# First pass of a four-layer graph network: the order of its steps on TensorE, ScalarE and VectorE

**Profile.** One profiled execution on the slowest core, in us unless ns is written; L12 is line 12 of the kernel. 1 busy time (PEld: TensorE's weight loads), 2 busy tenths in 40 slices (PEclk: granted clock), 3 DMA queues, 4 the chain that ended last, 5 costly groups with the idle time before them and its releaser, 6 DMA issues. The chain is left out here.

```text
span 2922.2 us, 61506 instructions
## 1 busy us (share of the span) xinstructions
PE 2287.9 (78%) x12592; PEld 1690.7 (58%) x12592; DVE 2067.2 (71%) x5247; ACT 1753.3 (60%) x6849; POOL 1700.4 (58%) x1751
## 2 busy tenths in 40 slices
PE   1588888888887575599960799997888868888886
PEld 1266666666665565465540577776666645565654
DVE  6699999999999688789988555553777743333333
ACT  0378888888887476655530466765777734434443
POOL 1266666666674777577731122224666637777776
PEclk9599999999999799799985799998999978888888
DMA  1067777777776677655530367775666632222221
GB/s 34 24 207 238 239 240 241 240 239 238 237 239 226 169 202 196 168 138 146 145 83 0 102 203 212 206 204 162 198 205 200 207 81 68 70 70 71 71 71 53
DMA packets 579218, 463.37 MB, mean 159 GB/s; under 512 B 103985, under 2 KB 469416, under 8 KB 579130
## 3 DMA queue, kind: packets, MB, share of 16 engines
q1 hardware_dynamic: 534792, 374.84, 41.9%
q0 software_dynamic: 43904, 87.26, 11.6%
q10 hardware_dynamic: 462, 0.60, 0.1%
HBM read 233.63 MB, written 231.21 MB: 159 GB/s over the span
## 5 line engine op out<-in xcount | busy, mean ns | idle before, releaser
L961 POOL DMA_INDIRECT dn_XS<-x,dn_ends x196 | 194.8, 994 | 236.5 <-PE dn_bank L1061 146.9
L839 POOL DMA_INDIRECT gi_XS<-tab,gi_src_now x196 | 207.0, 1056 | 102.2 <-issue 59.0
L821 POOL DMA_INDIRECT gc_XS<-tab,gc_src_now x196 | 202.4, 1033 | 102.1 <-PE gc_bank L758 60.7
L961 POOL DMA_INDIRECT dn_XD<-x,dn_ends x196 | 223.2, 1139 | 60.2 <-issue 60.2
L2048 POOL DMA_INDIRECT out<-gi_OUT,gi_now x196 | 209.9, 1071 | 59.7 <-issue 58.8
L1040 PE MATMUL dn_bank<-pair_mix,dn_YT 128*128 128x256 f32 x784 | 194.8, 391 | 49.5 <-DVE dn_YT L1142 49.1
L876 ACT ACTIVATE dn_sp_square<-dn_Y 128x128 f32<-128x128 f32 x784 | 230.0, 296 | 1.6 <-DVE dn_Y L1163 1.3
L821 POOL DMA_INDIRECT s_XS<-tab,s_src_now x196 | 190.9, 974 | 56.3 <-issue 45.1
L821 POOL DMA_INDIRECT ga_XS<-tab,ga_src_now x196 | 186.1, 950 | 63.8 <-issue 54.5
L856 DVE TENSOR_TENSOR_SCAN gi_AG<-same,gi_AG,gi_MS 128x512 f32<-128x512 f32 (+1 forms) x48 | 61.7, 1285 | 198.9 <-ACT gi_MS L2145 198.9
L1040 PEld LDWEIGHTS dn_bank<-pair_mix,dn_YT 128*128 128x128 f32 x784 | 141.4, 190 | 86.7 <-issue 40.8
(11 more groups left out here) (403 smaller groups left out, 7839.0 us busy)
## 6 DMA issues: line engine op xcount, KB each, us to landing
dn_X<-x SPq DMA_DIRECT2D x98, 256.0 KB
tab<-dn_X1R SPq DMA_DIRECT2D x98, 256.0 KB, 3.3
tab<-dn_H1R SPq DMA_DIRECT2D x98, 256.0 KB, 3.4
tab<-dn_X2R SPq DMA_DIRECT2D x98, 256.0 KB, 3.7
tab<-dn_X3R SPq DMA_DIRECT2D x98, 256.0 KB
x_own<-dn_XD SPq DMA_DIRECT2D x98, 128.0 KB
tab<-dn_HR SPq DMA_DIRECT2D x98, 128.0 KB
s_XD<-tab SPq DMA_DIRECT2D x49, 256.0 KB
```

Source lines behind the costliest of these rows:

```text
L821: pool.indirect_dma_start(self.bufs[b][:, j * T:(j + 1) * T], None, self.table, bass.IndirectOffsetOnAxis(ap=self.now[b][:, j:j + 1], axis ...
L839: pool.indirect_dma_start(self.bufs[b][:, j * T:(j + 1) * T], None, self.table, bass.IndirectOffsetOnAxis(ap=self.now[b][:, j:j + 1], axis ...
L961: pool.indirect_dma_start(buf[b][:, j * T:(j + 1) * T], None, x, bass.IndirectOffsetOnAxis(ap=ends[b][:, j, which:which + 1], axis=0)).the ...
```

**Old kernel.**

| what | value |
|---|---|
| median of 3 runs | 2931.38 us (2923.89 to 2931.63) |
| profiled execution: its time, its span | 2923.9 us, 2922.2 us |
| mean granted TensorE clock | 0.915 of full |
| busy share of the span: PE, DVE, ACT, POOL | 78%, 71%, 60%, 58% |

**Computes.**

```python
def _sage_conv(h, src, dst, Wl, bl, Wr, n_nodes):        # layer 0, twice
    msg = h[src]
    agg = jax.ops.segment_sum(msg, dst, num_segments=n_nodes)
    deg = jax.ops.segment_sum(jnp.ones((src.shape[0],), h.dtype), dst, num_segments=n_nodes)
    agg = agg / jnp.maximum(deg, 1.0)[:, None]
    return agg @ Wl + bl + h @ Wr
...
x = _layernorm(x + relu(_sage_conv(relu(_sage_conv(x, ...)), ...)))
x = _layernorm(x + _L1_gnn_ref(x, ...))   # attention: out = sum_r w_r * (alpha-weighted x @ W[r] + bias[r])
x = _layernorm(x + _L2_gnn_ref(x, ...))   # graph convolution: (norm-weighted sums) @ weight + bias
x = _layernorm(x + _L3_gnn_ref(x, ...))   # edge messages, then an MLP
```

**Patch.** The stage lists of the three engines are put in another order. On TensorE the mixed product moves from third to sixth place, behind h1 and the turned own rows. The own rows are turned into bank 5 instead of bank 6, so the waits that guard banks 5 and 6 change with them. On VectorE x1 and y2 get lag 3 instead of 2 and stand third and fourth; x2 and y3 stand side by side near the end, and taking h1 gets lag 2 instead of 3. On ScalarE relu of h2 comes first and the two later norms' squares move. No arithmetic and no transfer is added or removed.

```diff
--- before.py
+++ after.py
@@ -1048,12 +1048,12 @@
 
                 def mul_h1(g, h, b):
                     pe.wait_ge(xt, g + 1)
-                    clear(g, 1, (xdt, "e", 1, 1), (h2t, "n", 1, 0))
+                    clear(g, 1, (h2t, "n", 1, 0))
                     nc.tensor.matmul(B[6][:, :], k.wr1[:, :], XT[b][:, :], start=True, stop=True).then_inc(h1_mul, 1)
 
                 def mul_h2(g, h, b):
                     pe.wait_ge(h1t, g + 1)
-                    clear(g, 1, (xdt, "e", 1, 1), (h2t, "n", 1, 0))
+                    clear(g, 1, (h2t, "n", 1, 0))
                     nc.tensor.matmul(B[6][:, :], k.wr2[:, :], H1T[b][:, :], start=True, stop=True).then_inc(h2_mul, 1)
 
                 def turn_e(bank, buf, done):
@@ -1074,12 +1074,12 @@
 
                 def turn_d(g, h, b):
                     pe.wait_ge(own_arrived[b], (h + 1) * 32)
-                    clear(g, 1, (h2t, "n", 1, 0), (xdt, "e", 1, 0))
-                    turn_e(B[6], XD[b], d_turned)
+                    clear(g, 1, (joined, "e", 2, 0), (xdt, "e", 1, 0))
+                    turn_e(B[5], XD[b], d_turned)
 
                 def mul_a(g, h, b):
                     pe.wait_ge(summed, g + 1)
-                    clear(g, 2, (joined, "e", 2, 0))
+                    clear(g, 2, (xdt, "e", 1, 1), (joined, "e", 2, 0))
                     mul_e(B[5], AG[b], k.wl1[:, :], a_mul)
 
                 def mul_b(g, h, b):
@@ -1095,8 +1095,8 @@
                                                 k.rank_steps[:, :], start=True, stop=True)
                     last.then_inc(ranked, 1)
 
-                run(pe, ("e", 1, turn_d), ("n", 1, turn_x), ("n", 2, mul_mix), ("n", 2, turn_h1), ("e", 1, turn_s),
-                    ("n", 1, mul_h1), ("e", 2, rank), ("n", 1, mul_h2), ("e", 1, mul_b), ("e", 2, mul_a))
+                run(pe, ("n", 1, turn_x), ("n", 2, turn_h1), ("e", 2, rank), ("n", 1, mul_h1), ("e", 1, turn_d),
+                    ("n", 2, mul_mix), ("e", 1, turn_s), ("n", 1, mul_h2), ("e", 1, mul_b), ("e", 2, mul_a))
 
             @block.scalar
             def _(act):
@@ -1125,12 +1125,10 @@
                 copy_x = on(XT, B[4], xt_turned, xt, ACT.Copy, [yt])
                 relu_h1 = on(H1T, B[6], h1_mul, h1t, ACT.Relu, [h1_turned, h2_mul], bias=k.bl1_col[:, 0:1])
                 relu_h2 = on(H2T, B[6], h2_mul, h2t, ACT.Relu, [yt], bias=k.bl2_col[:, 0:1])
-                copy_d = on(XDT, B[6], d_turned, xdt, ACT.Copy, [b_mul])
-                run(act, ("e", 4, relu_h), ("n", 4, spread(sp3, y3, tile_of(Y3))),
-                    ("n", 2, relu_h2), ("n", 3, spread(sp2, y2, tile_of(Y2))), ("e", 1, copy_d),
-                    ("n", 1, copy_x),
-                    ("n", 2, spread(sp1, mixed, lambda b, j: B[2 + j // 2][:, (j % 2) * 2 * D:(j % 2) * 2 * D + D])),
-                    ("n", 1, relu_h1))
+                copy_d = on(XDT, B[5], d_turned, xdt, ACT.Copy, [b_mul])
+                run(act, ("n", 2, relu_h2), ("n", 1, copy_x), ("n", 4, spread(sp3, y3, tile_of(Y3))), ("e", 1, copy_d),
+                    ("n", 1, relu_h1), ("e", 4, relu_h), ("n", 3, spread(sp2, y2, tile_of(Y2))),
+                    ("n", 2, spread(sp1, mixed, lambda b, j: B[2 + j // 2][:, (j % 2) * 2 * D:(j % 2) * 2 * D + D])))
 
             @block.vector
             def _(dve):
@@ -1217,9 +1215,9 @@
                     v.tensor_copy(k.before[:, bass.ds(g * 2, 2)], B[0][:, SLOTS:2 * SLOTS + 2:SLOTS + 1]
                                   ).then_inc(matched, 1)
 
-                run(dve, ("e", 3, join), ("n", 2, add_y), ("n", 3, take_h1), ("n", 3, scale_x2),
-                    ("n", 4, scale_x3), ("n", 3, add_y3), ("e", 1, total), ("n", 2, scale_x1),
-                    ("e", 2, match), ("n", 2, scale_y2), ("e", 1, add_bias))
+                run(dve, ("n", 2, add_y), ("e", 3, join), ("n", 3, scale_x1), ("n", 3, scale_y2), ("n", 2, take_h1),
+                    ("e", 1, total), ("n", 4, scale_x3), ("e", 2, match), ("n", 3, scale_x2), ("n", 3, add_y3),
+                    ("e", 1, add_bias))
 
                 n = [0]
 
```

**Estimate beforehand.** The prediction took VectorE to bound the first pass at 8.18 us a step. Waits won of 0.22 us less 0.10 us left 0.12 us a step, 12 us over 98 steps, giving 2919 us, range 2893 to 2946 us.

**Effect.** New time over old: 1.087, so slower.

The changed kernel takes 3185.66 us (median, 3178.8 to 3189.13) beside 2931.51 us before: ratio 1.087, 95% interval 1.0845 to 1.0896. It is 254 us slower.

The account below looks back on a forecast made before the run.

Parts of the forecast that it names:

- VectorE sets the pace: First pass: VectorE limits the kernel, busy 190.39 of 200 us, against TensorE 174.37 and ScalarE 163.69, at a full clock.
- the ceiling: First pass: VectorE has 7.79 us of work per 8.18 us step, so an order wins at most 0.39 us, about 38 us.
- 0.22 us of waits won: First pass, VectorE: waits the new order saves per step, 0.13 us of VectorE's waiting being for the turned source rows.
- one relu less: First pass, bank 6: with the own rows taken out, the two products there wait for one relu fewer; no separate size.
- The rival of the forecast: First pass: a new ring through VectorE, TensorE and ScalarE takes 0.2 us over 8.18 us, giving 2951 us; slower by over 0.3%: 0.23.
- The small term: First pass, VectorE: y3 right behind the x2 it reads adds a gap, costing 0.10 us a step.

**Why the prediction was wrong.**

**The main cause.** The changed order makes VectorE wait twice in every step, side by side. Scaling x1 and y2 a step later put y2 ahead of the mixed product in the same step, since the product writes the banks that y2 reads. The turning of the source rows stands behind the product on TensorE, and the scan that needs it stands on VectorE behind y2, with one copy between. VectorE thus waits for 2.0 us of product and 0.4 us of turning, 2.59 us with the gaps between them (end of y2 at 510.10 to the scan at 512.69), with 0.6 us of its own work to cover them. The second is as long: h1 is copied into a buffer whose store SyncE issues in the same step, behind its wait for x1, and the store takes 2.2 us to land. At full clock VectorE stood idle 1.94 to 1.99 us a step by either. With both taken away (source rows turned ahead of the product, h1's rows stored one step earlier) the kernel took 2894.93 us, 1.0% less than before; with only the store moved 3181.53 us, with only the source rows moved 3093.38 us, and as changed 3185.66 us. With the store moved and the scan put two stages later on VectorE instead, TensorE's list as changed, it took 2937.86 us.

**VectorE sets the pace: right for before and for the kernel freed of both waits, wrong for the changed one.** The forecast took VectorE's idle time, 0.39 us a step or 38 us in all, as the most that an order can win. VectorE was 95% busy before, and in the kernel freed of both waits 97%, at 7.9 us a step (600 us over 76 steps) against 8.18 us. That is 30 us, within the 38. But the ceiling took VectorE's work as fixed, and it wasn't quite: busy 570.91 of 600 us before and 580.32 us in the freed kernel, it worked some 7.8 and 7.6 us a step. So about half of the 30 us was idle time won, and half came from shorter work; the scaling to x3, for one, took 755 ns before and 696 ns in the freed kernel.

**The step that failed: "0.22 us of waits won".** The forecast took the old waits as what an order could change, put new ones at nothing, and went no further than the trace of before. (Of the 0.22 us a row shows 0.13, the wait for the turned source rows; the rest had no row. The two products that wait for "one relu less" in fact wait no more for ScalarE's plain copy of the own rows.) That the mixed product's readers on VectorE run a step later it counted as a gain, and that very shift makes the product wait for them. In place of 0.22 us won, VectorE waited 2.8 us a step in the mean (108.9 and 47.6 us over 55 steps). The forecast had to walk the new lists: for each stage on VectorE, what it waits for, where that stands in TensorE's or SyncE's list, and what stands ahead of it there. Before, the mixed product started at the add of y, and VectorE had the copy of h1, x2, x3 and y3 to do until the scan, 2.9 us from the end of the add (506.68) to the end of y3 (509.58). These are rows of the kernel before (start, us, engine, line):

```profile
506.96 1.97 PE L1040 MATMUL dn_bank<-pair_mix,dn_YT 128*128 128x256 f32 x8 [0.71 <-DVE dn_YT L1142]
...
509.20 0.38 PE L1061 MATMUL dn_bank<-ident,dn_XS 128*128 128x128 f32 x2
...
509.84 0.75 DVE L1190 TENSOR_TENSOR_SCAN dn_AG<-same,dn_AG,dn_bank 128x256 f32<-128x256 f32 x1 [0.27 <-PE dn_bank L1061]
```

In the changed list the copy alone is left. That is a sum from rows that were at hand: 2.0 + 0.4 - 0.6 = 1.8 us a step, and the wait measured 1.99 us at full clock.

**A buffer was left out altogether.** The forecast said nothing on the copy of h1 moving from lag 3 to lag 2 while its store stayed at lag 4, which leaves no step between the store of the old rows and their overwriting. Nor did it say that SyncE, which works through one list, now waits for x1 of the running step (289.7 us in 600) ahead of that store. With x1's store moved to the end of the list, and the lags as changed, the wait for h1's store was gone as well; the time stayed at 3182.93 us, as the scan's wait was still there.

**The rival of the forecast named the wrong ring, and too small a loss.** It saw a ring from VectorE's add of y over x1 and y2 to the mixed product, ScalarE's squares, relu of h2 and back to the add, and gave it 20 us where 254 us were lost. One leg of it is in the true cause, y2 ahead of the product, but the way back is by the turned source rows and not by ScalarE. With the same ring and without the two waits the step is 7.9 us, so the ring doesn't bind.

**The small term was too small, and didn't matter.** The add of y3 right behind the x2 that it reads was to cost 0.10 us a step; 0.03 us of it was the gap behind a reciprocal of 128x4. In the changed kernel x2 ends at 505.84 and the add starts at 505.95, a gap of 0.11 us where there had been an overlap of 0.07 us: 0.18 us. The kernel freed of both waits pays it too and is still faster than before.

**The clock made it worse.** The forecast took a full clock as given. From 200 to 800 us the granted clock was 1.00 before and 0.87 to 0.89 in the changed kernel, a mean over stretches at its two levels, 2.4 and 1.2 GHz. In a step of the changed kernel at full clock TensorE stood idle 1.15 us ahead of the own rows and 1.65 us ahead of the mixed product, waiting for y2. In the step from 541 us on, the granted clock was 0.85 while the product ran (541 to 544 us), 0.58 behind it (544 to 547 us) and then 1.00 again; over the whole pass a matmul of the product took 508 ns instead of 391 ns. At full clock the changed kernel's step is 10.02 us (one copy of h1 to the next, 502.02 to 512.04), in the mean 10.9 us, and single steps took up to 12.1 us. So at full clock the two waits cost 1.84 us a step, 180 us over 98 steps, and the clock another 0.9 us, some 87 us. As the product stands in VectorE's wait, half a clock lengthens it. With only the store moved, a step at a granted clock of 0.50 (522 to 526 us) shows it:

```profile
522.10 3.75 PE L1040 MATMUL dn_bank<-pair_mix,dn_YT 128*128 128x256 f32 x8 [1.55 <-DVE dn_Y L1161]
...
526.54 0.75 DVE L1188 TENSOR_TENSOR_SCAN dn_AG<-same,dn_AG,dn_bank 128x256 f32<-128x256 f32 x1 [3.99 <-PE dn_bank L1061]
```

With the source rows turned ahead of the product and the store's wait still there, the products of two steps in a row, at a granted clock of 0.83 (500 to 510 us) and 1.00 (510 to 520 us), took 3.46 and 1.97 us:

```profile
501.00 3.46 PE L1040 MATMUL dn_bank<-pair_mix,dn_YT 128*128 128x256 f32 x8 [1.43 <-DVE dn_Y L1161]
...
510.85 1.97 PE L1040 MATMUL dn_bank<-pair_mix,dn_YT 128*128 128x256 f32 x8 [1.33 <-DVE dn_Y L1161]
```

VectorE waited 1.93 and 1.97 us ahead of the copy of h1 in them, much as in every other step (1.96 us in the mean), and steps took 9.8 to 10.3 us, whatever the clock. A slow product no longer held VectorE, and 92 us came back (3185.66 less 3093.38; 84 us by the ratios to the kernel before, 1.087 and 1.0583). The Trainium skill, "TensorE: Matmul & The Clock Gate", in "What's actually happening", has it that the throttled state is the default and that activity releases it. By that rule the waits ahead of TensorE's products would cost clock as well as time. The traces agree in part: 0.87 in the changed kernel, where TensorE was busy 151.05 of 200 us, and 1.00 in the one freed of both waits, busy 169.24 us. But with the source rows alone moved it was busy 148.58 us, no more than in the changed kernel, and had 0.96.

**The store's time.** A store of h1's rows, 256 KB, took 2.3 us from issue to landing in the changed kernel (the median; 2.2 us in the step shown), and 3.4 us before, where more was moved in the same time (240 GB/s instead of 180). The Trainium skill, "DMA: Bandwidth & Descriptors", in "Anatomy of one DMA", gives some 2.0 us as the fixed part of a DMA on GpSimd's path, most of it the receipt of the last write, and 436 GB/s for the data, which would make 2.6 us of 256 KB, an estimate. The store here is SyncE's, and measured a little less. The Trainium skill, "DMA: Bandwidth & Descriptors", in "Rules for kernel authors", says to issue a DMA early and to wait for it late. The edit of the store's lag does that, and the wait of 108.9 us in 600 was gone, though the time did not fall until the other wait was gone too.

**What to carry to other kernels.**

When stage lists of several engines are reordered, the old trace shows what work costs, not what will wait. For each stage of the pacing engine, follow its inputs and its buffer back through the other lists, up to the pacing engine's own last stage, and compare that round trip with the own work in between; a stage moved a step later or earlier must take its producers, its bank's next writer and its buffer's store along.

Two waits of equal length hide each other. The changed kernel took 1.087 of the time before; without the store's wait it took 1.086, without the scan's 1.058, and without both 0.990. Where a cure gives nothing, look whether the wait is gone and another has its size before the cause is given up.

**What was not expected of the hardware.**

A granted clock that had been 1.00 from 200 to 800 us fell to 0.87 from a change that neither adds nor removes work on TensorE. In the kernel with the source rows turned ahead but the store's wait left, at 10.0 us a step, it was 0.94 to 0.96, and in the one freed of both waits 1.00, though TensorE still waited 1.2 us ahead of each product there (95.0 us over 77), against 1.6 us in the changed kernel (87.7 us over 55). Why it was higher with the source rows turned ahead than in the changed kernel stays open.

The lag of h1's copy alone, put from 3 to 2 in the old order, cost 10.6%, 311 us for one digit in one list. The copy then waited 3.6 us a step (189.9 us over 53) for an h1 that TensorE turns behind the mixed product of the same step. That is the work of the lists and not of the hardware.
